# Three id slots with parts of 1, 3, 3 and 3 tables, weights split sooner, and gram pieces of two turns moved, in a recommendation tower on one core

**Profile.** The page is one execution under the profiler, slowest core; times in us unless marked ns, Lnnn a source line. Parts: engine busy times, 40 slices in busy tenths (PEclk is TensorE's granted clock), DMA queues, the critical chain, the costliest instruction groups (busy, mean ns, idle before and its releaser), DMA issues.

```text
span 359.6 us, 14584 instructions
## 1 busy us (share of the span) xinstructions
PE 325.3 (90%) x6336; PEld 304.4 (85%) x6336; DVE 266.3 (74%) x783; ACT 176.4 (49%) x280; POOL 247.9 (69%) x264
## 2 busy tenths in 40 slices
PE   0866799987999999999999999999999999997696
PEld 0856688876999999998999999998999999997585
DVE  3999978995988669867888678876985789712331
ACT  2555546372425645465445653564447453464214
POOL 4777777777777777777777777777777777775000
PEclk9999999996999999999999999999999999998999
DMA  8999533465422833273334632283326532441230
GB/s 192 265 256 243 150 107 120 128 203 157 114 74 95 227 81 98 67 244 104 102 72 160 188 98 71 66 249 95 94 71 209 139 97 67 145 100 48 67 80 0
DMA packets 33741, 46.26 MB, mean 129 GB/s; under 512 B 20300, under 2 KB 23628, under 8 KB 33677
## 3 DMA queue, kind: packets, MB, share of 16 engines
q1 hardware_dynamic: 24420, 27.49, 26.6%
q0 software_dynamic: 8192, 16.79, 17.6%
q10 hardware_dynamic: 1065, 1.04, 0.9%
HBM read 38.21 MB, written 7.09 MB: 126 GB/s over the span
## 4 chain that ended last, share of the span: by engine, by line
PE 70%; DVE 17%; DMA 5%; issue 4%; SPq 2%; ACT 1%; DVEq 0%
PE select_ps L688 34%; DVE onehot L541 12%; PE gram_ps L717 12%; PE mlp_ps L732 8%; PE turn_ps L702 7%; PE mlp_ps L744 4%; PE mlp_ps L734 3%; DVE tab_lo L514 2%; DMA ids_sb<-in_ids_cols 2%; SPq L279 1%; DMA z_dram<-gram_sb 1%; DMA half_dram<-gram_sb 1%; DMA late<-z_dram 1%; PE gram_ps L832 1%; DVE gram_sb L553 1%
## 5 line engine op out<-in xcount | busy, mean ns | idle before, releaser
L366 POOL DMA_INDIRECT rows_sb<-in_tbl,idx x256 | 247.0, 965 | 81.3 <-issue 76.6
L541 DVE TENSOR_SCALAR onehot<-ids_sb,row_ids_f 125x256 fp32r<-125x256 int32 x640 | 199.8, 383 | 19.7 <-DMA ids_sb<-in_ids_cols 13.9
L688 PE MATMUL select_ps<-onehot,tab_hi 125*128 125x256 f32 x640 | 166.7, 297 | 20.7 <-DVE tab_lo L514 10.8
L688 PE MATMUL select_ps<-onehot,tab_lo 125*128 125x256 f32 x640 | 159.8, 286 | 0.0
L688 PEld LDWEIGHTS select_ps<-onehot,tab_hi 125*128 125x128 f32 x640 | 124.5, 194 | 26.5 <-issue 21.4
L688 PEld LDWEIGHTS select_ps<-onehot,tab_lo 125*128 125x128 f32 x640 | 124.8, 195 | 0.0
L404 ACT COPY xt<-turn_ps 128x512 f32<-128x512 f32 (+1 forms) x65 | 79.5, 1227 | 28.8 <-PE turn_ps L702 25.6
L393 ACT COPY xt<-select_ps 128x256 f32<-128x256 f32 x50 | 33.8, 695 | 55.5 <-PE select_ps L688 44.9
L717 PEld LDWEIGHTS gram_ps<-xt 128*27 128x27 f32 x4096 | 43.8, 105 | 19.5 <-issue 10.8
L717 PE MATMUL gram_ps<-xt 128*27 128x27 f32 x4096 | 52.6, 193 | 8.0 <-issue 4.2
L702 PE MATMUL turn_ps<-ident,rows_sb 128*128 128x128 f32 x256 | 40.7, 282 | 0.0
(11 more groups left out here) (81 smaller groups left out, 272.8 us busy)
## 6 DMA issues: line engine op xcount, KB each, us to landing
ids_sb<-in_ids_cols SPq DMA_DIRECT2D x21, 384.0 KB
z_dram<-gram_sb SPq DMA_DIRECT2D x7, 864.0 KB, 4.4
rows_sb<-in_tbl,idx POOLq DMA_INDIRECT x256, 2.5
xt<-in_tbl SPq DMA_DIRECT2D x7, 448.0 KB
late<-z_dram SPq DMA_DIRECT2D x84, 26.0 KB
ids_sb<-in_ids_cols SPq DMA_DIRECT2D x17, 128.0 KB, 7.7
x_sb<-in_dense_t SPq DMA_DIRECT2D x8, 128.0 KB
late<-in_w SPq DMA_DIRECT2D x4, 256.0 KB
```

The costliest lines, as they stand in the source:

```text
L366: gp.indirect_dma_start(out=rows_sb[:, h % 2, f, :], out_offset=None, in_=gathered_tables[f], in_offset=bass.IndirectOffsetOnAxis(ap=idx[: ...
L541: ins = dve.tensor_scalar(onehot[:, (c0 + c) % RING, :], ids_sb[0:VP, n % 2, k % IDS_PART, :], row_ids_f[:, int(k == NS - 1), r:r + 1], No ...
L688: mm = pe.matmul(select_ps[:, s % 2, 0:COLS], tab[:, VAT[k] + r, :], onehot[:, (c0 + c) % RING, :], start=(r == 0 and tab is tab_hi), stop ...
```

**Starting point.**

| what | value |
|---|---|
| median of three runs | 361.54 us (360.41 to 362.17) |
| the profiled execution: its own time, span | 361.37 us, 359.6 us |
| TensorE matmul busy (PE) | 325.3 us, 90% |
| VectorE busy (DVE) | 266.3 us, 74% |
| GpSimd busy (POOL) | 247.9 us, 69% |
| ScalarE busy (ACT) | 176.4 us, 49% |
| mean granted clock of TensorE | 0.986 |
| PE idle before selects, until a one-hot was ready | 9.2 us in 10 waits |
| PE idle before the first select, until `tab_lo` was ready | 10.8 us |
| DVE idle before one-hots, until ids landed | 13.9 us in 6 waits, longest 5.0 |
| DVE idle before gram copies, until a gram was ready | 24.0 us in 15 waits |
| DVE idle before z splits, until z landed | 21.7 us in 7 waits, longest 8.7 |

**Task.**

```python
e = jnp.stack([tbl_f[ids[:, f]] for f in range(26)], axis=1)      # (2048, 26, 128)
combined = concatenate([dense[:, None, :], e], axis=1)            # (2048, 27, 128)
interactions = einsum('bfd,bgd->bfg', combined, combined)         # 27 x 27 per sample
flat = interactions[:, iu, ju]                                    # the 351 pairs above the diagonal
h = concatenate([dense, flat, dense], axis=1)                     # (2048, 607)
h = relu(h @ W_top1 + b_top1)                                     # 512
h = relu(h @ W_top2 + b_top2)                                     # 256
y = h @ W_top3                                                    # (2048, 1)
```

**Patch.** Ids have three slots instead of two, and a turn's ten tables come in parts of 1, 3, 3 and 3. At the start the ids of table 0 are issued before the gather indices, and the indices come in two transfers. The first three weight blocks are split by ScalarE in turn 0 and by VectorE at the head of turn 1, ahead of a gram copy; the others follow in turn 1. VectorE copies the gram ahead of the split of z at the end of each turn. In turns 0 and 1 TensorE runs the select of the next turn's table 0 between the two gram pieces.

```diff
+IDS_SLOTS = 3
-    PARTS = [(k, min(k + IDS_PART, NS)) for k in range(0, NS, IDS_PART)]
+    PARTS = [(max(k - IDS_PART, 0), k) for k in range(1, NS + 1, IDS_PART)]
-        ids_sb = sb("ids_sb", [P, 2, IDS_PART, COLS], I32)
+        ids_sb = sb("ids_sb", [P, IDS_SLOTS, IDS_PART, COLS], I32)
...
             def load_ids(i, n):
                 k0, k1 = PARTS[n]
-                pi, pn = (i, n - 2) if n >= 2 else (i - 1, NPART - 2 + n)
-                sp.wait_ge(onehot_ready, unit(pi, PARTS[pn][1], 0))
-                sp.dma_start(ids_sb[:, n % 2, 0:k1 - k0, :],
-                             ids_cols[i:i + 1, k0:k1, :].to_broadcast([P, k1 - k0, COLS])).then_inc(ids_in[n % 2], DMA)
+                p = (i - 1) * NPART + n
+                if p >= IDS_SLOTS:
+                    pi, pn = divmod(p - IDS_SLOTS, NPART)
+                    sp.wait_ge(onehot_ready, unit(pi + 1, PARTS[pn][1], 0))
+                else:
+                    sp.wait_ge(onehot_ready, unit(0, min((p + 1) * IDS_PART, NS - 1), 0))
+                sp.dma_start(ids_sb[:, p % IDS_SLOTS, 0:k1 - k0, :],
+                             ids_cols[i:i + 1, k0:k1, :].to_broadcast([P, k1 - k0, COLS])
+                             ).then_inc(ids_in[p % IDS_SLOTS], DMA)
...
-                sp.dma_start(weight_stage(s, n), src).then_inc(weight_in[s], DMA)
+                whole = n // 16 * 16
+                sp.dma_start(weight_stage(s, whole), src[0:whole, :]).then_inc(weight_in[s], DMA)
+                if whole < n:
+                    sp.dma_start(weight_stage(s, n)[whole:n, :], src[whole:n, :]).then_inc(weight_in[s], DMA)
...
-            sp.dma_start(idx[:, :, :], idx_in_order).then_inc(idx_in, DMA)
             load_one(0)
-            load_one(1)
+            sp.dma_start(idx[:, 0:1, :], idx_in_order[:, 0:1, :]).then_inc(idx_in[0], DMA)
             for k in range(1, NS):
+                load_one(k)
                 load_table(k)
-                if k + 1 < NS:
-                    load_one(k + 1)
+                if k == 2:
+                    sp.dma_start(idx[:, 1:HALVES, :], idx_in_order[:, 1:HALVES, :]).then_inc(idx_in[1], DMA)
...
-            load_ids(1, 0)
-            load_ids(1, 1)
+            for n in range(3):
+                load_ids(1, n)
             for i in range(1, TURNS):
-                load_ids(i, 2)
+                load_ids(i, 3)
...
-                for n in range(3, NPART):
-                    load_ids(i, n)
+                if i < LAST:
+                    load_ids(i + 1, 0)
...
                 write_z(i - 1)
                 if i < LAST:
-                    load_ids(i + 1, 0)
                     load_ids(i + 1, 1)
                 read_z(i - 1)
                 if i < LAST:
+                    load_ids(i + 1, 2)
                     load_x(i + 1)
...
# ScalarE, turn(i), behind copy_selected(i, k)
-                    if i == 1 and k in (1, 2, 3, 5, 6, 8):
-                        weight_hi((1, 2, 3, 5, 6, 8).index(k))
+                    if i == 0 and k >= NS - ZC:
+                        weight_hi(k - (NS - ZC))
+                    if i == 1 and k in (4, 5, 7):
+                        weight_hi((4, 5, 7).index(k) + ZC)
...
# VectorE, turn(i)
                     make_onehot(i, 2)
+                    if i == 1:
+                        for c in range(ZC):
+                            weight(c)
                     copy_gram(2 * i - 2, 1)
                     place_x(i)
                     for k in range(3, NS):
-                        if i == 1 and k >= 4:
-                            weight(k - 4)
+                        if i == 1 and k in (5, 6, 7, 9):
+                            weight((5, 6, 7, 9).index(k) + ZC)
                         make_onehot(i, k)
...
-                    if i == 1:
-                        weight(6)
                     split_x(i - 1)
                 if i < LAST:
                     make_onehot(i + 1, 0)
                     make_onehot(i + 1, 1)
+                copy_gram(2 * i, 0)
                 if i:
                     split_z(i - 1)
-                copy_gram(2 * i, 0)
...
# TensorE, turn(i)
+                if i < 2:
+                    turn_rows(2 * i + 1, 0)
+                    grams(2 * i, 0, 0)
+                    select(i + 1, 0)
+                    turn_rows(2 * i + 1, 1)
+                    grams(2 * i, 0, 1)
+                    turn_rows(2 * i + 1, 2)
+                    return
                 grams(2 * i, 0, 0)
                 turn_rows(2 * i + 1, 0)
```

More of the change, by code:

```diff
@@ L158, in build_dlrm @@
         small_in = sem("small_in")
-        idx_in = sem("idx_in")
+        idx_in = [sem(f"idx_in{s}") for s in range(2)]
         stage_in = [sem(f"stage_in{s}") for s in range(STAGES)]
@@ L171, in build_dlrm @@
         x_placed = sem("x_placed")
-        ids_one = [sem(f"ids_one{s}") for s in range(2 * IDS_PART)]
-        ids_in = [sem(f"ids_in{s}") for s in range(2)]
+        ids_one = [sem(f"ids_one{k}") for k in range(NS)]
+        ids_in = [sem(f"ids_in{s}") for s in range(IDS_SLOTS)]
         gathered = [[sem(f"gathered{a}_{g}") for g in range(GROUPS + a)] for a in range(2)]
@@ L240, in load_ids @@
                 k0, k1 = PARTS[n]
-                pi, pn = (i, n - 2) if n >= 2 else (i - 1, NPART - 2 + n)
-                sp.wait_ge(onehot_ready, unit(pi, PARTS[pn][1], 0))
-                sp.dma_start(ids_sb[:, n % 2, 0:k1 - k0, :],
-                             ids_cols[i:i + 1, k0:k1, :].to_broadcast([P, k1 - k0, COLS])).then_inc(ids_in[n % 2], DMA)
-            def load_one(k):
[L247 to L251, removed]
+                p = (i - 1) * NPART + n
[7 more added lines that the diff above has]
+                             ).then_inc(ids_in[p % IDS_SLOTS], DMA)
+            def load_one(k):
+                at = k if k < NS - 1 else IDS_PART - 1
+                if at != k:
+                    sp.wait_ge(onehot_ready, unit(0, IDS_PART, 0))
+                sp.dma_start(ids_sb[:, at // IDS_PART, at % IDS_PART, :], ids_cols[0:1, k, :].to_broadcast([P, COLS])
+                             ).then_inc(ids_one[k], DMA)
             def load_table(k):
@@ L359, in _ @@
                              base=0, channel_multiplier=1).then_inc(ident_ready, 1)
-            gp.wait_ge(idx_in, DMA)
             for h in range(HALVES):
+                if h < 2:
+                    gp.wait_ge(idx_in[h], DMA)
                 for g in range(groups(h)):
@@ L380, in weight_hi @@
                 else:
-                    act.wait_ge(weight_in[(0, 1, 2, 0, 2, 0)[m]], (1, 1, 1, 0, 2, 3)[m] * DMA)
+                    act.wait_ge(weight_in[(0, 1, 2, 0, 2, 0)[m]], (2, 2, 2, 0, 3, 4)[m] * DMA)
                 act.copy(split_of[m][1], split_of[m][0]).then_inc(hi_ready, 1)
@@ L517, in add_dense_weights @@
             def add_dense_weights():
-                dve.wait_ge(weight_in[0], 2 * DMA)
-                dve.wait_ge(weight_in[1], 2 * DMA)
+                dve.wait_ge(weight_in[0], 3 * DMA)
+                dve.wait_ge(weight_in[1], 3 * DMA)
                 dve.tensor_tensor(weight_stage(0, P), weight_stage(0, P), weight_stage(1, P), ALU.add
@@ L528, in make_onehot @@
             def make_onehot(i, k):
-                n = k // IDS_PART
                 if i == 0:
-                    dve.wait_ge(ids_one[k % (2 * IDS_PART)], (k // (2 * IDS_PART) + 1) * DMA)
-                elif k % IDS_PART == 0:
-                    dve.wait_ge(ids_in[n % 2], ((i - 1) * (NPART // 2) + n // 2 + 1) * DMA)
+                    p, at = divmod(k if k < NS - 1 else IDS_PART - 1, IDS_PART)
+                    dve.wait_ge(ids_one[k], DMA)
+                else:
+                    n = (k + 2) // IDS_PART
+                    p, at = (i - 1) * NPART + n, k - PARTS[n][0]
+                    if at == 0:
+                        dve.wait_ge(ids_in[p % IDS_SLOTS], (p // IDS_SLOTS + 1) * DMA)
                 for h in range(2):
@@ L540, in make_onehot @@
                         r = h * (VC[k] // 2) + c
-                        ins = dve.tensor_scalar(onehot[:, (c0 + c) % RING, :], ids_sb[0:VP, n % 2, k % IDS_PART, :],
+                        ins = dve.tensor_scalar(onehot[:, (c0 + c) % RING, :], ids_sb[0:VP, p % IDS_SLOTS, at, :],
                                                 row_ids_f[:, int(k == NS - 1), r:r + 1], None, ALU.is_equal)
@@ L787, in turn @@
                     layer2(i - 2, 0)
+                if i < 2:
[6 more added lines that the diff above has]
+                    return
                 grams(2 * i, 0, 0)
                 turn_rows(2 * i + 1, 0)
-                if i >= 2:
-                    layer2(i - 2, 1)
+                layer2(i - 2, 1)
                 grams(2 * i, 0, 1)
                 turn_rows(2 * i + 1, 1)
-                if i >= 2:
-                    result(i - 2)
+                result(i - 2)
                 if i < LAST:
```

**Effect.** Run time went up by 1.4%.

The changed kernel takes 366.75 us, the median of five runs (364.97 to 368.75), against 361.54 us for the kernel before: the ratio is 1.0135, with a 95% interval of 1.008 to 1.019. The forecast was 357.4 us, faster. Ratios here are taken over the executions in the faster of two states that the chip shows, beside those of the kernel before, so a ratio need not equal the quotient of two medians.

The account below looks back on a forecast made before the run. VectorE was taken to bound the first 90 us, TensorE the rest from turn 2. Gains of 0.5 + 1.3 + 1.7 + 1.3 = 4.8 us, less about 1, plus 0.3, gave 4.1 us: 357.4 us, between 354.6 and 360.2.

Parts of the forecast that it names:

- the start: Kernel start: ids issued at the indices' place, 0.81 instead of 1.28 us, let VectorE begin about 0.5 us earlier.
- The sum on VectorE: First 90 us: earlier start 0.5 us, filled wait in turn 1 1.3 us, no wait for ids 1.7 us.
- a wait of VectorE in turn 1 that weight splits fill: Turn 1, before a gram copy: three weight splits fill 2.92 us; a late gram copy leaves 1.3 us of gain.
- a wait for ids that falls away: End of turn 1: one-hots no longer wait for ids, loaded before the gram write; gain 1.7 us.
- TensorE then has work without a gap: After the end of turn 1: TensorE works gapless, so turn 2's first select runs at normal rate; gain 1.3 us.
- 1 us off for z: Layer 1: z of turn 0 still comes through the same twelve reads and may be awaited; about 1 us deducted.
- the other way that it named as strongest: First layer 1: TensorE waits for z, and the moved select stalls VectorE at both turn ends; gains lost, 362.5 us.
- The clock term: Turn 2, first select: 3.42 us long, ought to run at its normal rate, 2.11 us; gain 1.3 us.

**Why the prediction was wrong.**

**The main cause.** The change issues the ids of table 0 ahead of the gather indices. GpSimd's 256 gathers (they fetch table rows by these indices) then start at 7.63 us instead of 5.08 us, and since they run without a pause to the end, every one is late; TensorE, whose profile before shows no wait for gathered rows, waits 5.9 us for them. Put alone into the kernel before, this order costs 4.1 us (365.48 us, ratio 1.0112, 1.0068 to 1.0156). Taken out of the changed kernel, it gives back 0.0114 x 361.5 = 4.1 us (362.73 us, ratio 1.0021, 0.9989 to 1.0053). That leaves 0.8 us of the 4.9 us, within the interval. That the time hangs on the gathers is shown apart: with four of the 256 replaced by plain transfers, their stream 5 us shorter, the changed kernel was 5.4 us faster (361.77 us).

**The step that failed: the start, booked as a gain with no price.** The prediction said that moving the ids into the place of the indices brings VectorE's start forward by 0.5 us. It measured 0.35 us (6.62 against 6.97 us), and one pair of profiles cannot show so little: with the indices first this start lay anywhere from 5.97 to 7.49 us in five kernels, with the ids first from 6.53 to 6.62 us in three. What was left out is whose place it was. The prediction asked which engine is busy where, and found TensorE gapless from turn 2 on; GpSimd, busy 69% of the span, it left out. But of that engine's 81.3 us of idle time before gathers 76.6 us is "issue", about 0.30 us behind each gather: that is part of the work, not slack. From 46.42 to 289.67 us, six turns, the gathers took 40.5 us a turn; TensorE took 39.3 us a turn (from 135.98 to 293.02 us, four turns, at the same place of each). The gathers were the slower stream, and TensorE was catching up with them by over 1 us a turn. In the kernel before it had just not caught up at the end: at 291.22 us it turned rows whose gather had begun 2.80 us earlier, with 2.5 us the median from issue to landing. So no wait stood in the waits and no gather in the chain.

**The sum on VectorE came out, and did not reach the end.** The prediction put the earlier start, a wait of VectorE in turn 1 that weight splits fill, and a wait for ids that falls away at 0.5 + 1.3 + 1.7 = 3.5 us; the one-hots of turn 2 begin 3.27 us earlier (78.63 against 81.90 us). The step from there to the end of the kernel failed: "TensorE then has work without a gap". In the changed kernel TensorE waited 2.92 and 0.91 us for gathered rows in that stretch. In the changed kernel with the indices first again TensorE was 2.6 us ahead of the kernel before at the first block of layer 1 (most of it the low clock in the profile of the kernel before, told below), had lost that by turn 2 and was 2.75 us behind at turn 5, with 6.5 us of waits for gathered rows.

**Even without the gathers' pace no gain of the rest shows.** With sixteen gathers replaced by plain transfers in both kernels, the changed one (indices first) takes 358.17 us and the one before 358.36 us (ratios 0.9875 and 0.9904, each give or take 0.004). There TensorE waits 1.01 us for z of turn 0 at the first block of layer 1, and then twice more for 0.82 and 0.88 us. VectorE's lead hardly reached z of turn 0: it began to split it at 88.76 us in the changed one and at 87.86 us in the other, 81.8 and 81.9 us behind its first one-hot; in the two kernels with all gathers, at 89.61 us changed and at 90.43 us before, so that 0.82 us of the 3.27 us were left. The prediction took 1 us off for z; the other way that it named as strongest, TensorE waiting at layer 1 for z, was thus real, but it was not the loss. Its time, 362.5 us, is nearly what the changed kernel with the indices first takes (362.73 us); but there TensorE waited for gathered rows and not for z at that block, so the agreement is luck. The loss was the gathers, which the prediction did not name at all.

**The clock term came and went with the execution.** The prediction booked 1.3 us for a select of 3.42 us in the profile of before, which ought to take 2.11 us. In the changed kernel it did (81.31 to 83.4 us, at a granted clock of 1.00), and the wait of 2.92 us for rows began 1.8 us behind it. The granted clock in the profile of before, from 85 to 90 us, was 0.50 of full speed, that is the lower of the two levels, 1.2 GHz, after a stretch in which TensorE was busy 1.82 of 5 us. The row of that stretch and the next in the kernel before, then the same two in the kernel before with four gathers replaced, with the same order of work on TensorE there (TensorE busy, granted clock, DMA share, GB/s):

```profile
80.00:85.00 5.00, 1.82 (x95) 0.91 0.75 244
85.00:90.00 5.00, 4.91 (x59) 0.50 0.42 101
```

```profile
80.00:85.00 5.00, 4.04 (x149) 1.00 0.86 268
85.00:90.00 5.00, 5.00 (x139) 1.00 0.46 110
```

The old order ran through this stretch at full clock in the second. Of the four profiles with the old order on TensorE two show a dip in it; of the four with the new order one does, the changed kernel itself, 0.74 from 90 to 95 us, behind its wait for rows. A cost read from one profile was put down to the order of work, and the time of the changed kernel shows none of it come back. So it also is a part of any lead that is measured against these profiles.

**What stays open.** The gathers start 2.55 us later, and the order costs 4.1 us (2.5 to 5.6 on the kernel before). The lower end agrees with the delay alone. In the profile of the changed kernel the delay grows to 4.01 us by the last gather, since more gathers were stretched (20 of them took over 1.05 us, against 15), and the landing can take longer too: the rows that TensorE waited for at 94.95 us landed 5.61 us after their gather began, where the median is 2.5 us. But in the profile of the kernel before with the new start order the last gather is only 1.31 us late (330.27 us), and that was the fastest of its ten runs. How much of the rest is stretching, landing or the run was not separated. Why so little of VectorE's 3 us reaches z of turn 0 had no run of its own either.

**What to carry to other kernels.**

An engine that does one thing at a steady period from start to end is a stream: its end is its start plus count times period, and its gaps of "issue" are no slack. Compare its period per turn with the pace-setter's before moving anything ahead of what starts it; a stream that is a little slower than the busiest engine can bound the kernel from the end with hardly a wait in the profile to show it; look then at how far ahead of their use its results land, and whether that shrinks from turn to turn (here from 8.69 to 2.80 us behind the gather's start in five turns). And a gain early in the kernel is worth something only if the slower of the two streams gets it too.

**What the runs showed of the hardware.**

A much smaller transfer was no quicker here when it was issued second. The indices of the first 128 samples, 8 KB, were issued at 1.27 us behind 128 KB of ids, 0.46 us later than the 128 KB of all indices had been, and landed 6.1 us after that; GpSimd waited until 7.63 us. The 128 KB, first in line, landed after 4.0 us and let it start at 5.08 us. The groups of transfers in the changed kernel, first 12 us (KB each, us to landing):

```profile
ids_sb<-in_ids_cols SPq DMA_DIRECT2D x6, 128.0 KB, 7.5
...
idx<-in_idx SPq DMA_DIRECT2D x1, 8.0 KB, 6.1
```

Some gathers are lengthened, nearly all of them beside a VectorE operation with two input tensors. Of the 256 gathers of the changed kernel 20 took over 1.05 us: the first; 17 of the 70 that ran beside a split's subtraction or the one sum of weights; and 2 of the 185 others. Such an operation is not enough, though: eight gathers that ran wholly beside such operations took 0.94 or 0.95 us. This one ran beside the third of the weight splits that now stand together from 52.98 to 56.07 us:

```profile
55.15 1.70 POOL L376 DMA_INDIRECT rows_sb<-in_tbl,idx  x1 [0.30 <-issue]
```

It took 1.70 us where most take 0.95, 0.75 us more. The Trainium skill, page "SBUF — State Buffer", section "SBUF: two separate sides", says that VectorE and GpSimd share a pair of SBUF ports under an exclusive lock, which a VectorE operation with two SBUF inputs takes only against a GpSimd operation that reads SBUF. This trace agrees in part at most: a split has two such inputs and a gather reads its indices from SBUF, but the eight gathers that were not lengthened do not fit a lock that blocks each time. What lengthens a gather was not tested.
